# A two-layer attention CIN tower: gathers and one product moved forward, a second pair of exps added on GpSimd

**Trace summary.** The page is one execution under the profiler, slowest core; times in us unless marked ns, Lnnn a source line. Parts: engine busy times, 40 slices in busy tenths (PEclk is TensorE's granted clock), DMA queues, the critical chain, the costliest instruction groups (busy, mean ns, idle before and its releaser), DMA issues.

```text
span 2983.7 us, 103244 instructions
## 1 busy us (share of the span) xinstructions
PE 2649.7 (89%) x42248; PEld 2114.8 (71%) x42248; DVE 2191.5 (73%) x2178; ACT 1691.8 (57%) x2240; POOL 2039.7 (68%) x1220
## 2 busy tenths in 40 slices
PE   0759889889999889889999989888999999999998
PEld 0647667767777777767777777777777777777766
DVE  1447777768887777777888777776888888888862
ACT  1435555556665555555666655555666666666651
POOL 6747776767777767666777677676777777777740
PEclk9979898899999999999999999998999999999999
DMA  3141111112122222222222222221222222222243
GB/s 86 31 119 52 44 51 47 49 55 57 51 65 62 60 65 62 57 63 72 72 69 69 59 66 60 59 65 51 89 66 68 73 69 66 69 69 67 68 122 93
DMA packets 204746, 196.78 MB, mean 66 GB/s; under 512 B 52745, under 2 KB 201705, under 8 KB 204666
## 3 DMA queue, kind: packets, MB, share of 16 engines
q1 hardware_dynamic: 197114, 186.38, 22.6%
q0 software_dynamic: 7168, 9.03, 1.3%
q10 hardware_dynamic: 384, 0.26, 0.1%
HBM read 141.22 MB, written 61.77 MB: 68 GB/s over the span
## 4 chain that ended last, share of the span: by engine, by line
PE 29%; DVE 29%; issue 15%; POOL 11%; ACT 7%; DMA 6%; SPq 1%; DVEq 1%; ACTq 1%; POOLq 0%
DVE ex L538 16%; DVE sum L509 6%; PE pF L866 5%; PE pF L818 5%; POOL x L416 4%; PE pSX L914 4%; PE pSX L847 4%; DMA stage<-tbl_dram,idx 4%; POOL x L413 3%; ACT x L721 3%; DVE wphi L562 3%; PE pO L891 3%; DVE rec L523 2%; PE pR L902 2%; PE pO L879 2%
## 5 line engine op out<-in xcount | busy, mean ns | idle before, releaser
L681 ACT ACTIVATE ex<-pF 128x1600 f32<-128x1600 f32 x640 | 964.7, 1507 | 743.5 <-PE pF L866 743.2
L538 DVE TENSOR_TENSOR ex<-ex,pR 128x2000 f32<-128x2000 f32 x512 | 1123.3, 2233 | 177.7 <-PE pR L902 128.4
L408 POOL TENSOR_TENSOR pair<-ex 128x1600 f32<-128x1600 f32 x128 | 460.1, 3594 | 547.0 <-ACT ex L681 547.0
L866 PE MATMUL pF<-xphi,wphi 32*128 32x200 f32 x10240 | 652.4, 368 | 146.7 <-ACT xqT L675 65.7
L891 PE MATMUL pO<-cw_sb,x0T 124*128 124x200 f32 (+1 forms) x3328 | 650.1, 347 | 1.3 <-ACT x0T L668 1.3
L866 PEld LDWEIGHTS pF<-xphi,wphi 32*128 32x128 f32 x10240 | 446.1, 193 | 286.0 <-issue 126.6
L891 PEld LDWEIGHTS pO<-cw_sb,x0T 124*128 124x128 f32 (+1 forms) x3328 | 571.8, 195 | 65.0 <-issue 62.9
L423 POOL TENSOR_TENSOR x<-abc 128x1600 f32<-128x1600 f32 x128 | 368.3, 2878 | 164.8 <-PE pF L818 158.1
L416 POOL TENSOR_TENSOR x<-x,abc 128x1600 f32<-128x1600 f32 x128 | 463.8, 3623 | 10.0
L914 PE MATMUL pSX<-ex,vsel 128*32 128x200 f32 x8192 | 446.5, 336 | 0.0
L523 DVE RECIPROCAL rec<-pSX 128x200 f32<-128x200 f32 x128 | 180.2, 1408 | 335.0 <-PE pSX L847 335.0
(11 more groups left out here) (102 smaller groups left out, 2398.7 us busy)
## 6 DMA issues: line engine op xcount, KB each, us to landing
rec_bc<-r_rows SPq DMA_DIRECT2D x254, 200.0 KB
c_rows<-c SPq DMA_DIRECT2D x256, 100.0 KB
u<-c_rows SPq DMA_DIRECT2D x128, 200.0 KB, 2.4
cwq<-cw_b SPq DMA_DIRECT2D x96, 195.3 KB
x_scratch<-xsum SPq DMA_DIRECT2D x126, 125.0 KB, 3.2
xq<-x_scratch SPq DMA_DIRECT2D x96, 125.0 KB
r_rows<-rec SPq DMA_DIRECT2D x127, 50.0 KB, 1.9
e_rows<-ekf SPq DMA_DIRECT2D x8, 640.0 KB, 3.9
```

The source lines that it names most:

```text
L408: pool.tensor_tensor(pair[:], ex[:, u, :, 0, :], ex[:, u, :, 1, :], ALU.add).then_inc(s["pair_made"], 1)
L538: dve.tensor_tensor(ex[:, u, b, :, :], ex[:, u, b, :, :], pR[:, b % 2, 0:KH * G].unsqueeze(1).to_broadcast([P, Q, KH * G]), ALU.mult).then ...
L681: nc.scalar.activation(ex[:, u, :, r, :], pF[:, :, 0:KH * G], ACT.Exp).then_inc(s["exp_made"], 1)
L866: ins = pe.matmul(pF[:, b, h * G:(h + 1) * G], wphi[K * b:K * b + K, u, n:n + P], xphi[K * b:K * b + K, u, h * G:(h + 1) * G], start=True, ...
```

**Old kernel.**

| what | value |
|---|---|
| measured, median of 3 | 2997.8 us (2990.28 to 3000.4) |
| profiled execution | 2985.58 us, span 2983.7 us |
| busy: TensorE / VectorE / ScalarE / GpSimd | 2649.7 (89%) / 2191.5 (73%) / 1691.8 (57%) / 2039.7 us (68%) |
| GpSimd, L408 first pair of exps, x128 | 3594 ns each, 547.0 us idle before them, released by the exps |
| GpSimd, L413 and L416, the two products of x0 | 2882 and 3623 ns |
| GpSimd, L423 phi0; L385 and L386 abc | 2878 ns; 0.27 + 0.35 us |
| GpSimd, L393 a_s; L401 vsel | 0.35; 0.77 us |
| VectorE, L523 reciprocal, x128 | 1408 ns each, 335.0 us idle before them, released by the sums |
| plain turns, 2180 to 2900 us | 36 reciprocals in 720 us: 20.0 us a turn |
| two neighbouring plain turns, pair to pair | 808.03 to 827.94 us: 19.91 us |
| one turn with a step, product to product | 1499.80 to 1520.01 us: 20.2 us |

**Reference program.**

```python
e = stack([tbl_f[ids[:, f]] for f in range(40)], axis=1)       # 512 x 40 x 32
res = e
for wq, wk, wv, cw in layers:                                  # two layers, widths 40 -> 200 -> 200
    phi = einsum('bfk,bgk->bkfg', e * wk, res * wq)
    alpha = softmax(phi, axis=2)                               # over f
    x = alpha * transpose(e * wv, (0, 2, 1))[:, :, :, None]
    out = einsum('bkc,cj->bjk', x.reshape(B, 32, -1), cw[0])
    outs.append(out); res = out
z = concatenate(outs, axis=1).sum(axis=-1)                     # 512 x 400
h = relu(concatenate([z, dense_ctx], axis=1) @ W_top1 + b_top1)
h = relu(h @ W_top2 + b_top2)
y = h @ W_top3
```

**Patch.** GpSimd issues its gathers ahead of its first addition and not behind the products of x0. Behind these products it adds rounds 2 and 3 of the exps into the same tile `pair`, once TensorE has read the first pair from it (`pair_read`). TensorE sums three operands: the first pair behind phi round 3, round 4, and the second pair right behind round 4 in the next turn. VectorE makes `c` (the first layer's output times wq1) ahead of the third and fourth product.

```diff
@@ -407,6 +407,12 @@
                     pool.wait_ge(s["sums_made"], t)
                 pool.tensor_tensor(pair[:], ex[:, u, :, 0, :], ex[:, u, :, 1, :], ALU.add).then_inc(s["pair_made"], 1)
 
+            def add_pair2(t, u):
+
+                pool.wait_ge(s["exp_made"], t * 5 + 4)
+                pool.wait_ge(s["pair_read"], t + 1)
+                pool.tensor_tensor(pair[:], ex[:, u, :, 2, :], ex[:, u, :, 3, :], ALU.add).then_inc(s["pair2_made"], 1)
+
             def scale_x0(t, u):
                 v = x0[:, u, :].rearrange("p (g f) -> p g f", f=F)
                 pool.wait_ge(s["rec0_made"], t + 1)
@@ -442,11 +448,14 @@
                     make_as(t + 2, u)
                 if live(t):
                     make_vsel(t, u)
+                if fetched is not None:
+                    fetch_some(t, u, *fetched)
+                if live(t):
                     add_pair(t, u)
                 if live(t + 3):
                     scale_x0(t + 3, 1 - u)
-                if fetched is not None:
-                    fetch_some(t, u, *fetched)
+                if live(t):
+                    add_pair2(t, u)
                 if isinstance(t, int) and 124 <= t < QUADS:
                     load_early(t)
 
@@ -609,11 +618,11 @@
                 if live(t + 1):
                     max_a(t + 1, 1 - u)
                     make_w(t + 1, 1 - u)
+                if live(t + 2):
+                    make_c(t + 2)
                 if live(t - 1):
                     norm(t - 1, 1 - u, 2)
                     norm(t - 1, 1 - u, 3)
-                if live(t + 2):
-                    make_c(t + 2)
                 if live(t + 4):
                     low(t + 4, u)
                     guard0(t + 4, u)
@@ -835,19 +844,23 @@
 
                 if r == 1:
                     pe.wait_ge(s["pair_made"], t + 1)
+                elif r == 3:
+                    pe.wait_ge(s["pair2_made"], t + 1)
                 else:
                     pe.wait_ge(s["exp_made"], t * 5 + r + 1)
-                if r == 2 and counts(t):
+                if r == 1 and counts(t):
                     pe.wait_ge(s["rec_made"], t)
-                if r == 2 and counts(t - 1):
+                if r == 1 and counts(t - 1):
                     pe.wait_ge(s["xsum_kept"], t - 1)
                 for h in range(KH):
                     for b in range(NB):
-                        src = pair[:, b, h * G:(h + 1) * G] if r == 1 else ex[:, u, b, r, h * G:(h + 1) * G]
+                        src = pair[:, b, h * G:(h + 1) * G] if r != Q - 1 else ex[:, u, b, r, h * G:(h + 1) * G]
                         ins = pe.matmul(pS[K * b:K * b + K, :], sel[:, h, :], src,
-                                        start=(r == 2 and h == 0), stop=(r == Q - 1 and h == KH - 1),
+                                        start=(r == 1 and h == 0), stop=(r == 3 and h == KH - 1),
                                         skip_group_check=True)
-                if r == Q - 1:
+                if r == 1:
+                    ins.then_inc(s["pair_read"], 1)
+                if r == 3:
                     ins.then_inc(s["sums_made"], 1)
 
             def phi_of(t, u, r, step=False):
@@ -949,6 +962,7 @@
                     xsum_of(t - 2, u, 3)
                 if live(t - 1):
                     sums_of(t - 1, 1 - u, Q - 1)
+                    sums_of(t - 1, 1 - u, 3)
                 if live(t):
                     phi_of(t, u, 0, step)
                 if step:
@@ -965,14 +979,12 @@
                     out0_of(t + 2, 1, step)
                 if live(t):
                     phi_of(t, u, 3)
-                    sums_of(t, u, 2)
+                    sums_of(t, u, 1)
                 if live(t - 1):
                     xsum_of(t - 1, 1 - u, 0)
                     xsum_of(t - 1, 1 - u, 1)
                 if live(t):
                     phi_of(t, u, 4)
-                    sums_of(t, u, 3)
-                    sums_of(t, u, 1)
                 if live(t - 1):
                     xsum_of(t - 1, 1 - u, 2)
 
```

More of the change, by code:

```diff
@@ L184, in cin_tower @@
             x0_turned x0T_kept out0_made out0_kept z0_made z0_kept c_made c_stored u_loaded xphi_made
-            phi_made exp_made pair_made sums_made rec_made rec_spread rec_stored rec_copied mult_made x_summed xsum_kept spilled
+            phi_made exp_made pair_made pair_read pair2_made sums_made rec_made rec_spread rec_stored rec_copied mult_made x_summed xsum_kept spilled
             step_loaded step_turned step_kept step_made z1_added early_loaded last_rows dense_moved
```

**Forecast.** The prediction took GpSimd to bound gathering turns after the change, at 21.0 us, and the second addition to delay plain turns' reciprocal. It summed 2997.8 - 111 + 26 = 2913 us, rounded up to 2915, range 2870 to 2965.

**After the run.** The kernel now needs 4.6% less time.

The changed kernel takes 2856.98 us (median; 2853.07 to 2859.69), against 2994.04 us for the kernel before, measured beside it: ratio 0.9541, 95% interval 0.9515 to 0.9568. It is 137 us faster.

The account below looks back on a forecast made before the run.

Parts of the forecast that it names:

- The wait for the gathers: ScalarE's copy to ekf: waits 5.07 us once in two gathering turns, delaying z0, x0T, phi; gathers in front remove it.
- The size of the saving in the gathering turns: 60 gathering turns, bound by GpSimd after the change: 60 x (22.85 - 21.0) = 111 us less.
- The 22.85 us: Mean gathering turn before: 23.15 us in the first stretch, about 22.7 in the second, the third taken like the second.
- The forecast's sum: Whole kernel: 2997.8 - 111 + 26 = 2913 us, rounded up to 2915.
- Its bad case: GpSimd's additions hold the sums 2 us or more in 128 turns, gathers add: near 3190 us, 3030 at half; slower 0.08.
- the 195 us: Amount taken off 2998 us in the bad case's sum, 2998 - 195 + 256 + 130; no working given.
- GpSimd as the bound of gathering turns: GpSimd's instructions with both additions, gathers of 2.2 + 0.15 us and gaps of 0.3 add to 21.0 us a turn.
- the 0.45 us of other gaps: GpSimd's gathering turn: the forecast counts 0.15 us with the gathers and gaps of 0.3 us.
- c and the second addition: Plain turns: c frees about 0.7 us, but the second addition delays the reciprocal about 0.45 us, 0.3 with a contraction step.
- a net price: Some 66 turns x 0.4 = 26 us more, c and the second addition taken together.
- one group of sums is saved off the path: TensorE: its saved group of sums lies off the path to the reciprocal and next turn; no gain counted.

**Why the prediction was right in direction and wrong in size.**

**The main cause.** The change gains 137 us because the gathered rows no longer land later than ScalarE wants to copy them to ekf. The gathers moved alone took the kernel from 2991.0 to 2816.6 us, 174 us less. c ahead of the third product, on top of that, is worth another 77 us (2739.9 us with both). The second addition on GpSimd, with the three-operand sums, gives 117 us back (2857.0 us for the whole). The parts add to 134 us and not 137 us because they were timed beside another set of runs of the kernel before (median 2991.0 and not 2994.0 us).

**The wait for the gathers was the right mechanism.** The prediction said that ScalarE sits about 5 us in every second gathering turn before it copies the gathered rows, that z0, x0T and phi are late with it, and that the gathers in front take that away. All of it held: the wait was 140.1 us over the kernel before and is gone after. With the gathers at the end and the rest of the change kept, the wait was 239.7 us and the kernel took 3081.65 us. The kernel before with all four gathers of two turns at the end of the even turn took 2822.5 us, without the wait, though the gathers still stood behind the x0 products: what matters is when the rows land.

**The size of the saving in the gathering turns was the step that failed.** The prediction put it at 60 x (22.85 - 21.0) = 111 us; it measured 143.2 us, since these turns took 1432.1 / 60 = 23.87 us before and 1288.9 / 60 = 21.48 us after. The 22.85 us came from two stretches of the trace, 244 to 707 and 946 to 1440 us, that were cut by eye. By the starts of the first addition the first gathering loop runs from 152.9 to 646.7 us and the second from 888.1 to 1356.9 us. So 60 and 83 us of plain turns were averaged in, of which only two turns were taken out, and the first loop's turn of 51.5 us was left out.

Four turns are far dearer than the rest, the second of the first loop and the last of each loop: 51.5, 33.3, 33.7 and 33.9 us before, 45.9, 25.5, 26.6 and 25.7 us after. They save 28.6 us, where the forecast allows 4 x 1.85 = 7.4 us. The other 56 turns took 22.85 us each before and 20.81 us after (one of 25.4 us among them), 114.6 us less in all, where the forecast allows 103.6 us. That 22.85 us is the mean of just these 56 is luck: the stretches held too many plain turns and two of the four dear ones. With the gathers alone moved to the front the last turns of the loops fell as far (26.2, 27.3 and 27.8 us); why the landing costs more there was not followed up.

The forecast's sum falls short of the 132.5 us between the two spans by 47 us: 32 us in the gathering turns and 18 us in the plain turns (below), less 3 us at the start and the end. Its bad case does not come out of its own terms: the 195 us in it is given no working, and with half of the two costs 2998 - 195 + (256 + 130) / 2 is 2996 us and not 3030 us.

**What the prediction did not name** is that 140 us of waiting cost 172 us (the fall of the gathering turns with the gathers alone in front). TensorE's granted clock fell behind the wait. The windows of one gathering turn before; columns are us, busy time and count of TensorE, its weight loads, VectorE, ScalarE and GpSimd, granted clock, DMA share, GB/s:

```profile
439.40:446.00 6.60, 3.66 (x65) 2.86 (x65) 3.56 (x4) 1.53 (x6) 6.10 (x7) 1.00 0.20 52
446.00:453.00 7.00, 5.40 (x42) 4.43 (x43) 2.69 (x2) 4.85 (x7) 0.33 (x1) 0.50 0.26 83
453.00:457.00 4.00, 4.00 (x17) 3.76 (x20) 3.96 (x6) 0.92 (x1) 3.00 (x1) 0.60 0.20 42
457.00:475.80 18.80, 18.07 (x322) 14.51 (x319) 13.24 (x13) 12.55 (x16) 13.48 (x11) 1.00 0.12 28
```

And two rows of its timeline:

```profile
447.23 1.72 PE L866 MATMUL pF<-xphi,wphi 32*128 32x200 f32 x16 [3.87 <-ACT x0T L668]
...
452.29 4.54 PE L891 MATMUL pO<-cw_sb,x0T 124*128 124x200 f32 x14
```

TensorE idled 3.87 us, up to 447.23; its granted clock was 1.00 from 439.4 to 446 us and 0.50 (1.2 of 2.4 GHz) from 446 to 453 us. Phi lasted 1.72 us where it takes 0.96 us at 456.75 in the same trace, and the first half of out0 4.54 us where it takes 2.64 us in the gathering turn after the change. That agrees with the Trainium skill, TensorE: Matmul & The Clock Gate, section What's actually happening: throttled is the clock's default state, and activity releases it. After the change, the mean granted clock is 0.986 where it was 0.955. With the gathers alone in front it is 0.987, and TensorE is busy 2582.1 us with the multiplications that took it 2649.7 us before, 67.6 us less. How much of this lies on the chain that sets the time was not measured: it is enough for the 32 us between 140 and 172, but that the clock makes all of them is not shown.

**GpSimd as the bound of gathering turns was right.** The prediction added up 21.0 us; the median of these turns is 20.66 us. In the one from 429.66 to 450.28 us (20.62 us) GpSimd's instructions and the 0.30 us between the two gathers add to 20.53 us, so 0.09 us is left of the 0.45 us of other gaps that the forecast counted.

**c and the second addition were seen, but weighed together.** The prediction said that c frees 0.7 us, that the second addition then makes the last sum start about 0.45 us later than before (0.3 with a step), and that 66 plain turns cost 26 us. The sign held and the size was too high: plain turns (20.0 us by the forecast, also from a stretch cut by eye) went from 20.11 to 20.40 us without a step and from 20.20 to 20.40 us with one (turns 98 to 123), 7.6 us in all 62, also because two dear turns behind the gathering loops shrank (24.8 to 20.5 us and 22.1 to 20.5 us). The prediction put only a net price on the two, so it did not say that the kernel without the second addition would be the better one. In plain turns with a step, 20.20 us became 19.64 us with the gathers and c in front and 20.40 us with the second addition added to that.

**Why the second addition costs.** In gathering turns it makes GpSimd the bound: their median is 20.66 us, against 19.4 to 19.7 us with the gathers and c in front and one addition. In plain turns GpSimd is not busy all the time, and idles 2.08 us in the one shown. There two paths start at the end of the x0 products, GpSimd's second addition and TensorE's transposes with what follows them, and the reciprocal, which leads the next turn, waits for both. One plain turn with a step of the whole change, from its timeline:

```profile
2301.66 3.60 POOL L408 TENSOR_TENSOR pair<-ex 128x1600 f32<-128x1600 f32 x1 [2.08 <-ACT ex L690]
...
2308.25 3.59 POOL L422 TENSOR_TENSOR x<-x,abc 128x1600 f32<-128x1600 f32 x1
...
2311.82 3.62 POOL L414 TENSOR_TENSOR pair<-ex 128x1600 f32<-128x1600 f32 x1
...
2314.64 0.86 PE L858 MATMUL pSX<-ex,sel 128*32 128x200 f32 x16
...
2315.49 0.88 PE L858 MATMUL pSX<-pair,sel 128*32 128x200 f32 x16
...
2316.53 1.41 DVE L532 RECIPROCAL rec<-pSX 128x200 f32<-128x200 f32 x1 [2.32 <-PE pSX L858]
```

The second addition ends at 2315.44 and the last group of sums starts at 2315.49. But TensorE had done round 4's group only at 2315.50 (2314.64 + 0.86), so with TensorE's order as it is an earlier addition would have gained this turn next to nothing (an estimate from these times); in gathering turns and plain turns without a step TensorE waits about 0.2 us for the addition. What the prediction left out is here: one group of sums is saved off the path, as it said, but another one moves onto it. Behind the transposes there was one group of 0.86 us, and now there are two. With the gathers and c in front and one addition, the reciprocal starts 3.93 us behind the x0 product (1414.12 to 1418.05); in the whole change it starts 4.69 us behind it (2311.84 to 2316.53). The 0.76 us between them is the 0.76 us between the turns (19.64 and 20.40 us). No run has the one without the other, so how much of the 117 us is the addition and how much the moved group is not shown.

In exchange TensorE does 2048 of 6144 multiplications of the sums less, but TensorE's busy time falls only from 2570.4 us (gathers and c in front, one addition) to 2548.1 us. The second addition without c in front was not run.

**What to carry to other kernels.**

Where a stretch of turns is dearer than its neighbours, find its borders by an instruction that comes once a turn before you take a mean; windows cut by eye put the gathering turns before 61 us too low in all (22.85 and not 23.87 us, 60 times), and four dear turns, which no mean shows, gave 28.6 us of the 143.2 us. Move an asynchronous load by when its reader wants it, and not only by where its issuer is idle: four gathers in an even turn did nearly as well as two and two in front (2822.5 and 2816.6 us). A change of several parts wants a price for each part: here two parts were worth 174 and 77 us and the third cost 117 us, and a sum in which they are netted hides that the best kernel was one without the third. When work moves from one engine to another, look also at what it leaves on the first engine's path: here one group of sums less in all was one group more where the reciprocal waits.

**What the runs showed of the hardware.**

A gather of 128 rows holds GpSimd for 0.94 to 0.98 us, with 0.30 us between two, while in the kernel before, in the turn whose copy waited 5.07 us, the second gather landed 3.9 us after its issue began (440.72 to 444.61). Over the kernel before the medians of the two figures are 0.964 and 3.6 us (of the landings that its trace gives). That agrees with the Trainium skill, Perfetto Trace Analysis, section DMA Instruction — SWDGE (GPSIMD): the interval of such an instruction ends when its descriptors are made, and not when the data has moved.

A wait can cost more than its length: 140.1 us of ScalarE's waits went along with 172.3 us in the gathering turns, and behind such a wait TensorE ran at 0.50 of its clock for about 7 us. That the clock makes up the whole difference is not shown.

On GpSimd, products of 1600 elements a partition took 2.88 us where one operand is repeated along the innermost dimension (x0 by the reciprocal, phi0), and 3.62 us where it is repeated along the middle one (x0 by abc); the addition of two full operands took 3.59 us.
